# The shifts of a graph attention: their three bfloat16 parts made by GpSimd instead of VectorE

## The diff under test

GpSimd gets a loop over the units that waits until VectorE has made a unit's whole shift in float32, splits it into the three bfloat16 parts with the same four operations, and signals TensorE. VectorE ends its part with the whole shift, which lies in one of two buffers in turn, and waits before it makes shift u until the parts of shift u-2 are made. The step at which TensorE turns the shifts moves from 5 to 6 behind the raising, and the one at which ScalarE keeps them from 6 to 7, under the same cap.

```diff
 SHIFT_AT, SHIFTS_TURNED_AT, SHIFTS_KEPT_AT = ([min(at + later, u * STEPS - 1) for u, at in enumerate(RAISED_AT)]
-                                              for later in (2, 5, 6))
+                                              for later in (2, 6, 7))
...
-        self.best = sb("a_best", [P, 4, PARTS], F32)
+        self.best = sb("a_best", [P, 5, PARTS], F32)
...
+    shifts_whole, split_steps = sem("shifts_whole"), sem("split_steps")
...
+            chain = Chain(pool, split_steps)
+
+            def split_shift(u):
+                rest = att.best[:, u % 2, :]
+                pool.wait_ge(shifts_whole, u + 1)
+                if u >= 2:
+                    pool.wait_ge(shifts_turned, u - 1)
+                twice = lambda ap: ap.unsqueeze(2).to_broadcast([P, PARTS, 2])
+                parts = att.shift_cols[:, u % 2, :, :].rearrange("p k (q n) -> p k q n", n=QUADRANT)
+                for n in range(SHIFT_PARTS - 1):
+                    chain(pool.tensor_copy(parts[:, :, :, n], twice(rest)))
+                    if n < SHIFT_PARTS - 2:
+                        chain(pool.tensor_tensor(rest, rest, parts[:, :, 0, n], ALU.subtract))
+                pool.tensor_tensor(parts[:, :, :, SHIFT_PARTS - 1], twice(rest),
+                                   twice(parts[:, :, 0, SHIFT_PARTS - 2]), ALU.subtract).then_inc(shifts_ready, 1)
+
+            for u in range(UNITS):
+                split_shift(u)
...
             def shift(u):
+
                 c, h = divmod(u, HEADS)
-                best, logit, top, rest = (att.best[:, n, :] for n in range(4))
+                best, logit, top, rest = (att.best[:, n, :] for n in (2, 3, 4, u % 2))
+                if u >= 2:
+                    dve.wait_ge(shifts_ready, u - 1)
...
-                chain(nc.vector.scalar_tensor_tensor(rest, a_dst, 0.2, top, ALU.mult, ALU.subtract))
-                if u >= 2:
-                    dve.wait_ge(shifts_turned, u - 1)
-                twice = lambda ap: ap.unsqueeze(2).to_broadcast([P, PARTS, 2])
-                parts = att.shift_cols[:, u % 2, :, :].rearrange("p k (q n) -> p k q n", n=QUADRANT)
-                for n in range(SHIFT_PARTS - 1):
-                    chain(nc.vector.tensor_copy(parts[:, :, :, n], twice(rest)))
-                    if n < SHIFT_PARTS - 2:
-                        chain(nc.vector.tensor_tensor(rest, rest, parts[:, :, 0, n], ALU.subtract))
-                nc.vector.tensor_tensor(parts[:, :, :, SHIFT_PARTS - 1], twice(rest),
-                                        twice(parts[:, :, 0, SHIFT_PARTS - 2]), ALU.subtract).then_inc(shifts_ready, 1)
+                nc.vector.scalar_tensor_tensor(rest, a_dst, 0.2, top, ALU.mult, ALU.subtract).then_inc(shifts_whole, 1)
```

## What the kernel has to compute

```python
def gat_conv(x, src, dst, n, W, att_src, att_dst, bias, concat):
    H, C = att_src.shape
    xp = (x @ W).reshape(n, H, C)
    a_s = (xp * att_src).sum(-1)
    a_d = (xp * att_dst).sum(-1)
    e = jax.nn.leaky_relu(a_s[src] + a_d[dst], 0.2)
    m = jax.ops.segment_max(e, dst, num_segments=n)
    ex = jnp.exp(e - m[dst])
    denom = jax.ops.segment_sum(ex, dst, num_segments=n)
    alpha = ex / (denom[dst] + 1e-16)
    msg = xp[src] * alpha[:, :, None]
    out = jax.ops.segment_sum(msg, dst, num_segments=n)
    out = out.reshape(n, H * C) if concat else out.mean(1)
    return out + bias
```

## Baseline

| what | value |
|---|---|
| time, median of 3 | 3779.87 us (3772.43 to 3780.83) |
| the profiled execution's own time | 3778.12 us |
| its span | 3775.7 us |
| VectorE (DVE) busy | 2373.7 us, 63% |
| ScalarE (ACT) busy | 1858.3 us, 49% |
| TensorE (PE) matmul busy | 2601.1 us, 69% |
| GpSimd (POOL) busy | 815.0 us, 22% |
| DVE weighing, L1651 | 800 times, 776.4 us |
| DVE raising, L1621 | 768 times, 792.3 us |
| ACT relu, L1532, and exponential, L1539 | 800 times each, 732.4 and 721.0 us |

### Profiler output for the unedited kernel

The page is one execution under the profiler, slowest core; times in us unless marked ns, Lnnn a source line. Parts: engine busy times, 40 slices in busy tenths (PEclk is TensorE's granted clock), DMA queues, the critical chain, the costliest instruction groups (busy, mean ns, idle before and its releaser), DMA issues. The chain is left out here.

```text
span 3775.7 us, 42333 instructions
## 1 busy us (share of the span) xinstructions
PE 2601.1 (69%) x11778; PEld 1334.7 (35%) x11781; DVE 2373.7 (63%) x3811; ACT 1858.3 (49%) x2478; POOL 815.0 (22%) x896
## 2 busy tenths in 40 slices
PE   5777667553333333333579899999948999999895
PEld 2333356533333333333433233333335333333231
DVE  6888574421111111111279999999764999999996
ACT  2666533210000000000059898899923898988894
POOL 0000000047777777777300000000000000000000
PEclk9998788765555555555579999999967999999997
DMA  1333300071111111111100404030210030221200
GB/s 42 105 105 113 99 11 1 15 291 26 26 26 26 26 27 26 26 27 26 25 14 9 115 9 115 9 92 28 61 52 14 9 97 23 66 58 35 60 1 18
DMA packets 159811, 184.62 MB, mean 49 GB/s; under 512 B 31698, under 2 KB 112658, under 8 KB 159636
## 3 DMA queue, kind: packets, MB, share of 16 engines
q1 hardware_dynamic: 133020, 155.24, 14.0%
q0 software_dynamic: 26624, 27.32, 3.8%
HBM read 125.84 MB, written 56.64 MB: 48 GB/s over the span
## 5 line engine op out<-in xcount | busy, mean ns | idle before, releaser
L1460 PE MATMUL psum<-counts 128*65 128x270 f32 (+1 forms) x3200 | 1226.8, 506 | 82.6 <-DVE counts L1651 63.3
L1065 POOL DMA_INDIRECT counts<-relation_table,item_lists x832 | 785.1, 944 | 457.5 <-issue 252.3
L1210 PE MATMUL psum<-counts 128*128 128x64 f32 x1664 | 408.5, 427 | 635.4 <-DMA counts<-relation_table,item_lists 633.6
L1651 DVE SCALAR_TENSOR_TENSOR counts<-counts 128x782 f32<-128x782 f32 x800 | 776.4, 971 | 95.6 <-ACT counts L1539 95.1
L1621 DVE SCALAR_TENSOR_TENSOR counts<-counts,a_level 128x782 f32<-128x782 f32 x768 | 792.3, 1032 | 16.1 <-DMA counts<-counts_table 6.7
L1539 ACT ACTIVATE counts<-psum,a_src 128x782 f32<-128x782 f32 x800 | 721.0, 901 | 136.4 <-PE psum L1449 135.0
L1532 ACT ACTIVATE psum<-counts,a_src 128x782 f32<-128x782 f32 x800 | 732.4, 916 | 24.4
L1096 DVE TENSOR_TENSOR counts<-psum,item_lists 128x512 f32<-128x512 f32 x208 | 143.6, 692 | 886.7 <-PE psum L1210 886.3
L1460 PEld LDWEIGHTS psum<-counts 128*65 128x65 f32 x3200 | 376.1, 137 | 751.5 <-issue 558.9
L1210 PEld LDWEIGHTS psum<-counts 128*128 128x128 f32 x1664 | 370.5, 328 | 674.2 <-issue 674.2
L732 ACT ACTIVATE stat<-stat,eps 128x25 f32<-128x25 f32 (+1 forms) x6 | 1.9, 317 | 1158.1 <-DVE stat L722 1158.1
(11 more groups left out here) (283 smaller groups left out, 1603.2 us busy)
## 6 DMA issues: line engine op xcount, KB each, us to landing
counts<-counts_table SPq DMA_DIRECT2D x200, 391.0 KB, 3.8
counts_table<-count_staging SPq DMA_DIRECT2D x25, 1600.0 KB, 7.1
counts<-relation_table,item_lists POOLq DMA_INDIRECT x832, 2.4
relation_table<-r_made SPq DMA_DIRECT2D x25, 512.0 KB, 5.3
counts<-a_dst_rows SPq DMA_DIRECT2D x32, 391.0 KB, 3.6
stored_lists<-counts SPq DMA_DIRECT2D x1, 832.0 KB
item_lists<-stored_lists SPq DMA_DIRECT2D x1, 832.0 KB
x_nodes<-in_x SPq DMA_DIRECT2D x1, 800.0 KB, 4.5
```

The source lines that it names most:

```text
L1065: nc.gpsimd.indirect_dma_start(out=rows[:, slot, u, :], out_offset=None, in_=table, in_offset=bass.IndirectOffsetOnAxis(ap=index[:, i:i + ...
L1210: nc.tensor.matmul(core.psum[:, bass.ds(blocks[u] * D, D)], hots[:, slot, u, :], rows[:, slot, u, :], start=False, stop=True, skip_group_c ...
L1460: last = nc.tensor.matmul(sums_psum[:, lo:hi], att.values[:, j, u % HEADS, :], att.expd[:, n % WEIGHT_RING, lo:hi], start=(j == 0), stop=( ...
L1651: nc.vector.scalar_tensor_tensor(expd, expd, HUGE, att.slices[:, g % SLICE_RING, :], ALU.min, ALU.mult).then_inc(weighted, 1)
```

## Forecast, written ahead of the run

VectorE was taken to bound the pace in the two attention layers. 28 shifts at 0.78 us gave 21.8 us, less 2 us for the layers' first units: 19.8 us faster, so 3760 us, range 3751 to 3773 us.

## On the chip

The edit hardly moved the run time (-0.27%).

The kernel takes 3768.79 us (median, 3763.64 to 3774.07) where the kernel before took 3779.14 us in the runs beside it: the ratio is 0.9973, with a 95% interval of 0.9964 to 0.9983. It is faster by about 10 us, half of the 19.8 us that the sum forecast.

What follows compares the result with a forecast made beforehand.

Steps and rivals of the forecast that it cites:

- VectorE bounds the pace: In the two attention layers VectorE waited only 15.4 us from 3160 to 3680 us; relieving it saves 0.80 us a unit.
- 0.78 us a unit inside a chunk: In steady attention units ScalarE moves up with VectorE, winning 0.7 to 0.8 us each: 28 x 0.78 = 21.8 us.
- Nothing lost in the six units that begin a chunk: Where the turn cannot move, GpSimd has 2.5 us for four operations estimated at about 2 us, so no loss.
- The first unit of each layer: Nothing hides the shifts there; slower GpSimd and its hand-over add perhaps 1 us, twice: 2 us lost.
- The way to the other side: GpSimd's small operations cost about 1 us each and hold VectorE up over 1 us a unit: about 3790 us; slower 0.05.

## Looking back

### Why the prediction was right in its direction and its sum nearly twice too large

**The main cause.** A unit is one head over a quarter of the destinations; its 25 steps go over the blocks of sources, and TensorE must have turned its shifts into rows and ScalarE kept them before its first step. In each step VectorE weighs one block's exponentials with the edge counts and raises one block of a later unit's levels, about 1.8 us in all, and this sets the pace of the attention layers. The change takes 0.91 us of VectorE's time out of each unit of about 50 us. With two of the three parts left out, the first written by the last operation of VectorE's own shift and nothing put on GpSimd, a unit inside a chunk went from 50.11 to 49.20 us and the kernel from 3775.24 to 3751.21 us, ratio 0.9930. The change itself gets only 10 us (3779.14 to 3768.79, ratio 0.9973, 0.9964 to 0.9983), because two things take back the rest. GpSimd's four operations take 3.7 us beside a busy VectorE, which makes TensorE's turn of the shifts 1.42 us late in the six units that begin a chunk. And keeping the shifts one step later costs 0.26 us in each of the other units.

**VectorE bounds the pace: right.** The prediction read this from VectorE's few waits, 15.4 us in 520 us, and priced the relief at 0.80 us a unit from the four operations' rows. It was 0.91 us: what now follows the operation that ends the float32 shift starts 0.08 us behind it, where the first cast, which needed its result, started 0.20 us behind.

**0.78 us a unit inside a chunk: too large.** The prediction held that ScalarE would come earlier by as much as VectorE. With the relief alone it did, and the whole 0.91 us was won. With the change it didn't: keeping the shifts one step later puts ScalarE's copy of them directly ahead of the unit's first step, and TensorE waits for it (0.25 us where the later step is the only edit). The delay runs on over the value products and ScalarE's copy of the sums to a weighing that had 0.13 us to spare and in the change waits 0.16 us for its exponential. With the later step as the only edit, units inside a chunk grew by 0.26 us, from 50.11 to 50.37, and the kernel went from 3775.24 to 3781.30 us, ratio 1.0016 (1.0006 to 1.0025). So 0.91 less 0.26 leaves 0.65 us, and the change's units show 0.64.

**Nothing lost in the six units that begin a chunk: wrong, the largest miss.** The prediction gave GpSimd 2.5 us there and estimated its four operations at 2 us; no row of GpSimd beside a busy VectorE stood behind the 2 us. The room was about right, the cost was not: they take 3.7 us. Each took 0.82 to 0.92 us with VectorE busy, though 0.21 to 0.25 us with VectorE idle. TensorE waited 1.36 us in the unit shown, and those units went from 48.83 to 49.34 us instead of down to 47.92, which they reached with the same steps and no work on GpSimd. That is 0.51 lost where 0.78 was expected won, 1.29 us in each of six, 7.7 us. With two operations on GpSimd instead of four, and the third part left out, they fell to 47.91 us and the kernel went from 3778.59 to 3755.45 us: the chain's length is the cause.

**The first unit of each layer: 1 us lost was expected, 0.3 was lost.** Nothing hides the shifts there, and VectorE is idle while GpSimd works, so GpSimd's operations are short. TensorE's turn started 3.32 us behind the reduction where it had been 3.04, and the interval from this reduction to the next grew by the same 0.28 us (53.55 to 53.83).

**The sum again.** 19.8 us forecast, less 7.7 in the units that begin a chunk, less 0.14 us in each of 22 other units, 3.1, and 1.4 back for the two first units: 10.4 us. The profiled attention work, first reduction to last, shrank by 10.0 us, and the medians differ by 10.35. The same can be estimated without the prediction: relief of 0.91 us in 30 units is 27.3 us, less 1.42 in six (8.5), less 0.26 in 22 (5.7), less 1.2 in the two first units (2.4, 53.83 against 52.64 us without GpSimd's work), leaves 10.7. These sums are good to a few us, no better: with the relief alone the profiled attention work shrank by 26.2 us and the medians by 24.0.

**The range held, in part by luck.** The measured 3768.79 us lies within 3751 to 3773 us, but the sum was over 9 us off, and the range was wide enough for a loss that the prediction had put at nothing.

**The way to the other side: half of it was true.** The rival had each small operation on GpSimd at about 1 us, VectorE held up by them for over 1 us a unit, and the kernel at 3790 us. GpSimd's operations did cost nearly 1 us each. But VectorE wasn't held up: weighings took 968 ns on average where they had taken 971, and units inside a chunk are 49.47 us with GpSimd's work and 49.46 without it. A slower kernel came, for another reason, where the turn isn't moved: with GpSimd's parts at the old steps TensorE waited 1.35 us in a unit inside a chunk and the kernel went from 3775.24 to 3787.74 us, ratio 1.0031 (1.0019 to 1.0044). So the later step, which costs 0.26 us a unit by itself, is what makes the hand-over to GpSimd pay.

### What to carry to other kernels

Before a chain of small operations goes to an engine that looks idle, price it by how that engine runs beside the busy one, not by how long the operations are: here GpSimd needed about the time of one VectorE operation, 0.9 us, for each of its own, with 7 columns or with 14. Count the places where the schedule can't give way: six units of 32 cost 7.7 of the 19.8 us expected. And when a consumer is moved one step later to hide a delay, look at what then lies directly ahead of the next stage: the spare time eight steps behind the shift was 0.13 us, and the move used it up.

### What the runs showed of the hardware

GpSimd's small operations end with VectorE's. Here are the change's groups for GpSimd's lines on this tile (min/median/max of one, ns):

```profile
L1379 POOL CAST a_shift_cols<-a_best x64: 244/867/924, 1939.3 to 3671.9; 128x14 bf16<-128x14 f32 x64
L1381 POOL TENSOR_TENSOR a_best<-a_best,a_shift_cols x32: 207/826/831, 1939.6 to 3671.1; 128x7 f32<-128x7 f32 x32
L1382 POOL TENSOR_TENSOR a_shift_cols<-a_best,a_shift_cols x32: 250/870/875, 1940.2 to 3672.3; 128x14 bf16<-128x14 f32 x32
```

Of the 128, the 112 in the units that are neither a layer's first nor its last all end 0.06 to 0.12 us behind the end of a VectorE operation on 128x782 float32 with two inputs in SBUF, and start 0.76 to 0.82 us ahead of that end. Their starts follow each other by 0.9 to 1.0 us, and by 0.27 to 0.33 us in the first unit of a layer, where VectorE is idle. In a layer's last unit both happen within one chain, since VectorE has nothing more to raise there and runs out of work after two weighings (the first DVE line below):

```profile
2701.26 1.85 DVE L1663 SCALAR_TENSOR_TENSOR counts<-counts 128x782 f32<-128x782 f32 x2
2701.41 0.92 POOL L1379 CAST a_shift_cols<-a_best 128x14 bf16<-128x14 f32 x1 [44.81 <-DVE a_best L1656]
2702.41 0.77 POOL L1381 TENSOR_TENSOR a_best<-a_best,a_shift_cols 128x7 f32<-128x7 f32 x1
2703.24 0.25 POOL L1379 CAST a_shift_cols<-a_best 128x14 bf16<-128x14 f32 x1
2703.57 0.25 POOL L1382 TENSOR_TENSOR a_shift_cols<-a_best,a_shift_cols 128x14 bf16<-128x14 f32 x1
2703.77 0.97 DVE L1663 SCALAR_TENSOR_TENSOR counts<-counts 128x782 f32<-128x782 f32 x1 [0.66 <-ACT counts L1558]
```

The first two operations end about 0.1 us behind the two weighings, and a cast of the same size that took 0.92 us takes 0.25 with VectorE idle. This looks like GpSimd waiting until VectorE lets go of something that both need. No run changed VectorE's operands, so which of their properties holds GpSimd up stays open.

The Trainium skill, page "SBUF — State Buffer", section "SBUF: two separate sides", has a rule for it: the pair of ports that VectorE and GpSimd share is an exclusive lock for a whole instruction, taken by a VectorE operation in a 2-port mode or with two SBUF inputs, the latter only against a GpSimd operation that reads SBUF. By that rule, the trace agrees: VectorE's weighing and raising have two SBUF inputs, and GpSimd's operations end with them. It also says that the one that starts first blocks the other; here VectorE lost nothing that can be measured (49.47 against 49.46 us a unit).

The Trainium skill, page "Perfetto Trace Analysis", section "GPSIMD Engine Instruction", advises to time GpSimd by the spacing of starts and not by the reported spans. Here both tell much the same: 0.89 to 1.00 us of spacing beside spans of 0.82 to 0.92.
